# Two of sixteen query pairs multiplied as raw fp32, with other waits, buffers and fillers around the query loop

## The chip, the cores and the metric

The kernel runs on the 8 NeuronCores of one Trainium2 chip, one image of a batch of 8 on each core, with no traffic between cores. The metric is the device time in microseconds of the slowest core, for one launch. Of the kernel before, three runs were timed (428.88, 428.90 and 429.79 us), and one more execution was taken with the hardware profiler.

## The reference

The input `x` is 8 x 256 x 128 x 128 in float32. Two residual layers follow each other:

```
x = x + conv_attention(group_norm(x))     # linear attention, 4 heads of 32
x = x + dynamic_conv(group_norm(x))       # 1x1 conv, weights adapted per image

conv_attention(x):  q, k, v = qkv_w @ x          # each 128 x N, N = 16384
                    q = softmax(q, over the 32 of a head) * scale
                    k = softmax(k, over N);  v = v / N
                    context = k @ v.T            # 32 x 32 per head
                    y = conv_w @ (context @ q) + conv_b
                    y = instance_norm(y) * gamma + beta
dynamic_conv(x):    hid = silu(mean(x) @ w_se1.T)           # 16 values
                    w = w_conv + (hid @ w_se_out.T)         # 256 x 256 per image
                    out = w @ x
```

## The kernel before, in words

The 16384 positions of an image are cut into 32 chunks of 512; the 256 channels into two halves (`h`) of 128 partitions. `x_sb` holds the whole image in SBUF. All instructions are written out by hand, one stream for each engine, and joined by semaphores; an engine executes its stream in order, so a wait holds all that stands behind it. SP issues all transfers from one queue.

**Stage 1, statistics (0 to 63 us).** SP loads `x` in 19 pieces (two chunks each up to chunk 23, then one) and the last chunk in halves (lines 249 to 255). VectorE takes `bn_stats` of each chunk (line 918) as it lands, ScalarE the sums of the second half of chunks 22 to 27 (`SIDE`, lines 483 and 485). `MOST` (line 124) says how many chunks are aggregated early (28, in two instructions that stand after chunks 28 and 29, line 925); the other 4 are aggregated after the last chunk (line 934). TensorE sums over the groups (lines 661, 664, 668). `warm(n)` (line 653) issues n fillers: matmuls of the identity whose result nobody reads. An fp32 matmul is two instructions in the trace.

**Stage 2, attention (63 to 262 us).** For each chunk: k and q by the projection, exponentials, the context sum and the Gram matrix of q. The normalised q go to DRAM (`q_dram`).

**Stage 3, the query loop (265 to 317 us).** The output of attention is folded into one 256 x 128 matrix `MT`, applied to q. The loop runs over `PAIRS` = 16 pairs of chunks. A pair is loaded raw (`load_queries`, line 267; five raw buffers for pairs 0 to 9, three of them for the rest, so that the other two can take adapter weights early). It is then split into a high part (`mix_high`, the value rounded to the fp32r format that TensorE takes in one pass; pairs 0, 1, 2 and the even ones by ScalarE, line 569, the odd ones from 3 by GpSimd, line 412) and a low part (`mix_low`, the rest, always GpSimd, line 422). Split pairs lie in three slots; `mix_high` of pair n waits until pair n-3 is multiplied. TensorE multiplies high x high, high x low and low x high (`PARTS`), 12 matmuls of 512 columns a pair (line 803), into a ring of PSUM. VectorE adds the result to `x_sb` (line 1069).

ScalarE also sums the squares of the new `x_sb` for the second norm (`squares`, line 585): pairs 0 to 9 by two (`WIDE` = 5, 2048 elements an instruction, "wide"), pairs 10 to 15 singly (1024, "narrow"), each for both halves. Each square waits for the one before it (line 589), because they write the same scratch. ScalarE's order is fixed by lines 618 to 622: first half of square n, high part of pair 2n + 6, second half. Before that stand small operations on vectors (lines 594 to 614).

**Stage 4, second norm and adapted weights (317 to 335 us).** TensorE sums the squares over the groups (line 845), VectorE and GpSimd form the scale (lines 1084, 443, 444), TensorE the hidden vector (line 851), ScalarE and VectorE its silu (lines 638, 1093), and TensorE adds the adapter to the weights (line 859, 64 instructions of 256 columns, four side by side on 32 columns each). Two groups of fillers stand on this path (lines 847 and 853). The adapter weights `se_w` are loaded in 512 KB pieces into raw buffers that are free (`load_se`, lines 321 to 330).

**Stage 5, the last convolution (335 to 426 us).** 32 chunks, 12 matmuls each (line 881), added on VectorE and stored. The split of its first chunk is made by GpSimd in stage 3 (lines 438 to 441).

Of the kernel before, what the change touches and what calls it, by code (L numbers as in the profile page):

```python
# [6 lines left out]
BF16 = mybir.dt.bfloat16  # L7
ALU = mybir.AluOpType
ACT = mybir.ActivationFunctionType
# [15 lines left out]
def block_program(nc, x, x_tok, qkv_t, conv_t, vecs_in, w1_t, se1_t, se_w, out):  # L25
# [38 lines left out]
    with ctx:  # L64
# [16 lines left out]
        wT = sb("wT", [P, NH, 3 * HID])  # L81
# [32 lines left out]
        sT = sb("sT", [P, NH, P])  # L114
# [9 lines left out]
        MOST = NCH - 4  # L124
        SIDE = [MOST - 6 + 2 * n for n in range(3)]
# [24 lines left out]
        q_pairs = [pair_slots[n % 3] for n in range(PAIRS)]  # L150
# [3 lines left out]
        raw_slot = [n % 5 if n < 10 else (n - 10) % 3 for n in range(PAIRS)]  # L154
        raw_use = [raw_slot[:n + 1].count(raw_slot[n]) for n in range(PAIRS)]
        q_raw = [raw_slots[raw_slot[n]] for n in range(PAIRS)]
        raw_before = [n - 5 if n < 13 else n - 3 for n in range(PAIRS)]
        scratch = work[:, 4 * T:6 * T].bitcast(BF16).rearrange("p (c n) -> p c n", c=4)
        scratch_last = wT[:, :, :].rearrange("p h o -> p (h o)").bitcast(BF16)[:, 0:2 * T].rearrange("p (c n) -> p c n", c=2)
# [7 lines left out]
        x1_first = xt_flat[:, 0:4 * T].rearrange("p (s h n) -> p s h n", s=2, h=NH)  # L167
# [60 lines left out]
        LOWS = PAIRS + 1  # L228
# [17 lines left out]
        @block.sync  # L246
        def _(sp):
# [80 lines left out]
            load_se(1, 3)  # L328
# [15 lines left out]
        def _(pool):  # L344
# [65 lines left out]
            def mix_high(n):  # L410
                mix_high_ready(pool, n)
                gp.tensor_copy(q_pairs[n][:, :, 0, :], q_raw[n]).then_inc(mixh_pool, 1)

            def mix_low(n):
                if n < 3:
                    pool.wait_ge(mixh_act, n + 1)
                elif n % 2 == 0:
                    pool.wait_ge(mixh_act, n // 2 + 2)
                else:
                    pool.wait_ge(mixh_pool, n // 2)  # L420
                for c in ((0, 1), (1, 2)) if n == 1 else ((0, 2),):
                    gp.tensor_tensor(q_pairs[n][:, c[0]:c[1], 1, :], q_raw[n][:, c[0]:c[1], :],  # L422
                                     q_pairs[n][:, c[0]:c[1], 0, :].bitcast(F32), ALU.subtract).then_inc(mixl_ready, 1)
# [8 lines left out]
            for n in range(3, PAIRS):  # L432
                if n % 2 == 1:
                    mix_high(n)
                mix_low(n)


            pool.wait_ge(ring_full, NH * (PAIRS - 2))
# [21 lines left out]
        def _(act):  # L460
# [106 lines left out]
            def mix_high(n):  # L567
                mix_high_ready(act, n)
                sc.activation(q_pairs[n][:, :, 0, :], q_raw[n], ACT.Copy).then_inc(mixh_act, 1)
# [24 lines left out]
            act.wait_ge(a_ready, 1)  # L594
            for h in range(NH):
                sc.activation(MEANX[:, h:h + 1], DELTA[:, h:h + 1], ACT.Identity, bias=vecs[:, 0, h:h + 1])
            act.drain()
            for h in range(NH):
                sc.activation(TT[:, h:h + 1], MEANX[:, h:h + 1], ACT.Identity, scale=-1.0, bias=vecs[:, 0, h:h + 1])
                sc.activation(ADSQ[:, h:h + 1], DELTA[:, h:h + 1], ACT.Square, scale=A[:, h:h + 1])  # L600
            act.drain()
            for h in range(NH):
                sc.activation(CC[:, h:h + 1], TT[:, h:h + 1], ACT.Identity, scale=A[:, h:h + 1], bias=vecs[:, 2, h:h + 1])
                sc.activation(MEANX[:, h:h + 1], DELTA[:, h:h + 1], ACT.Identity, scale=A[:, h:h + 1], bias=meanx[:, h:h + 1])
            sc.activation(NADSQ, ADSQ, ACT.Copy, scale=-1.0)
            act.drain()
            for h in range(NH):
                ins = sc.activation(MEAN1[:, h:h + 1], CC[:, h:h + 1], ACT.Identity, bias=MEANX[:, h:h + 1])
            ins.then_inc(mean1_ready, 1)
            act.wait_ge(se1_in, 16)  # L610
            for h in range(NH):
                ins = sc.activation(se1R[:, h, :].rearrange("p (j i) -> p j i", i=JS),
                                    se1T[:, h, :][:, :, None].to_broadcast([P, J, JS]), ACT.Copy)
            ins.then_inc(se1r_ready, 1)
# [31 lines left out]
        def _(pe):  # L646
# [149 lines left out]
            def mixed(n):  # L796
                pe.wait_ge(mixl_ready, n + 1 if n == 0 else n + 1 + LOWS - PAIRS)
                for h in range(NH):
                    if n >= 2:
                        pe.wait_ge(ring_used, NH * (n - 2) + h + 1)  # L800
                    for c in range(2):
                        for m, (a, b) in enumerate(PARTS):
                            last = mm(mix_ring[n % 2 * NH + h][:, c, :], MThl[:, a, h * P:(h + 1) * P],  # L803
                                      q_pairs[n][:, c, b, :], start=(m == 0), stop=(m == len(PARTS) - 1))
                    last.then_inc(ring_full, 1)
# [41 lines left out]
            warm(5, ring[3])  # L847
# [5 lines left out]
            warm(4, ring[3])  # L853
# [42 lines left out]
        def _(dve):  # L896
# [16 lines left out]
            for n, (c0, size) in enumerate(pieces):  # L913
                dve.wait_ge(x_in[n], 16)
                for c in range(c0, c0 + size):
                    for h in range(NH):
                        if h == 0 or not SIDE[0] <= c < SIDE[0] + 2 * len(SIDE):
                            ins = v_.bn_stats(bn[:, h, c, :], x_sb[:, c, h, :])  # L918
                if n == 0:
                    ins.then_inc(shift_seen, 1)  # L920
                if MOST <= c0 < MOST + NH:
                    dve.drain()
                    if c0 - MOST == 1:
                        dve.wait_ge(side_ready, 1)
                    v_.bn_aggr(mv[:, 0, c0 - MOST, :], bn[:, c0 - MOST, 0:MOST, :].rearrange("p c s -> p (c s)"))
            dve.drain()
            v_.tensor_scalar(CC, mv[:, 0, :, 0], MORE, None, ALU.mult)
            v_.tensor_scalar(TT, mv[:, 0, :, 1], MORE, None, ALU.mult).then_inc(xmost_ready, 1)
# [227 lines left out]
```

## Time and profile before

| | us |
|---|---|
| median of 3 runs | 428.90 (428.88 to 429.79) |
| the profiled execution's own time | 428.55 |
| its span, slowest core (core 0) | 426.8 |
| spans of the 8 cores | 421.4 to 426.8 |
| TensorE busy on core 0 | 362.2 (85%) |
| VectorE | 317.5 (74%) |
| ScalarE | 276.6 (65%) |
| GpSimd | 270.3 (63%) |

The span runs from the first to the last instruction of a core; the time of an execution is a little longer (here 1.75 us). Times in rows are microseconds from the start of the span of the core that is named, on core 0 where none is. PE is TensorE (PEld its weight loads), DVE VectorE, ACT ScalarE, POOL GpSimd, SPq the queue of SyncE. Busy shares are means over stages with different limits: TensorE is busy through stages 2, 3 and 5, and has gaps in stages 1 and 4. The granted clock of TensorE is given as a share of 2.4 GHz.

### The profile page before, as it was taken

The page shows a single profiled execution, that of the slowest core. Times are in us where ns is not written, and L with a number is a line of the kernel's source. Part 1 is how long each engine was busy: PE and PEld are TensorE (multiplying, and loading weights), DVE is VectorE, ACT ScalarE, POOL GpSimd, SP SyncE. Part 2 cuts the span into 40 slices and gives each one's busy share as a digit, 9 for nine tenths or more (in the row PEclk, how much of TensorE's full clock was granted, in tenths as well). Part 3 has the DMA queues.
Part 4 walks back from the last instruction along what each step waited for, and adds up shares of the span by engine and source line. Part 5 has one row for each costly group of instructions (what it writes and reads, how often), then busy time and mean ns, then how long its engine had stood idle before and what let it go on. Part 6 is the DMA issues. An engine that isn't in the chain of part 4 may idle for free.

```text
span 426.8 us, 6188 instructions; the slowest of 8 cores (421.4 to 426.8 us)
## 1 busy us (share of the span) xinstructions
PE 362.2 (85%) x2094; PEld 310.4 (73%) x2094; DVE 317.5 (74%) x529; ACT 276.6 (65%) x477; POOL 270.3 (63%) x182
## 2 busy tenths in 40 slices
PE   0000099999999999999999999999798999999996
PEld 0000087789988999889988998777577688888885
DVE  3687576988888888888888875888750377777775
ACT  1200607999999999999999986688594244444441
POOL 2400012998899888898889888999752144444441
PEclk9999999999999999999999999999985899999999
DMA  7999956245443454335443457692740054444445
GB/s 208 321 344 339 338 189 156 85 139 147 139 116 119 149 147 115 125 134 149 138 117 117 149 152 243 165 319 74 232 147 0 2 210 188 193 196 198 198 195 199
DMA packets 24784, 73.57 MB, mean 172 GB/s; under 512 B 2608, under 2 KB 2736, under 8 KB 24496
## 3 DMA queue, kind: packets, MB, share of 16 engines
q1 hardware_dynamic: 24752, 73.17, 52.5%
q8 instruction: 17, 0.28, 0.3%
q14 instruction: 15, 0.12, 0.1%
HBM read 47.99 MB, written 26.21 MB: 174 GB/s over the span
## 4 chain that ended last, share of the span: by engine, by line
PE 67%; SPq 7%; DMA 7%; POOL 7%; ACT 5%; issue 4%; DVE 2%; DVEq 1%; ACTq 0%; POOLq 0%
PE PS L881 20%; PE PS L680 20%; SPq L250 7%; PE PS L698 6%; DMA x_sb<-x 5%; ACT wT L590 4%; PE PS L728 3%; PE PS L729 3%; PE PS L737 3%; PE PS L730 3%; PE PS L718 3%; DMA work<-q_dram 2%; PE PS L656 2%; PE PS L859 1%; POOL qhl L422 1%
## 5 line engine op out<-in xcount | busy, mean ns | idle before, releaser
L680 PE MATMUL PS<-xhl,wqk 128*128 128x512 f32 x384 | 104.6, 408 | 0.1
L881 PE MATMUL PS<-xhl,e_hl 128*128 128x512 f32 x372 | 84.6, 389 | 0.0
L881 PEld LDWEIGHTS PS<-xhl,e_hl 128*128 128x128 f32 x372 | 69.7, 188 | 14.5
L393 POOL TENSOR_TENSOR xt_hl<-xt,xt_hl 128x1024 fp32r<-128x1024 f32 x32 | 70.6, 2206 | 8.8 <-ACT xt_hl L518 8.8
L680 PEld LDWEIGHTS PS<-xhl,wqk 128*128 128x128 f32 x384 | 67.5, 189 | 11.7 <-issue 0.3
L451 POOL TENSOR_TENSOR xhl<-x_sb,xhl 128x512 fp32r<-128x512 f32 x32 | 41.5, 1298 | 51.3 <-ACT xhl L634 48.4
L401 POOL TENSOR_TENSOR work<-work,bn 128x512 f32<-128x512 f32 x32 | 58.5, 1827 | 19.8 <-DVE bn L996 19.8
L634 ACT ACTIVATE xhl<-x_sb 128x512 fp32r<-128x512 f32 x62 | 39.0, 631 | 45.2 <-PE PS L881 45.2
L656 PE MATMUL PS<-ident 128*128 128x128 f32 x96 | 17.3, 341 | 53.9 <-DMA x_sb<-x 53.9
L1113 DVE SCALAR_TENSOR_TENSOR x_sb<-PS,sm,x_sb 128x512 f32<-128x512 f32 x64 | 45.8, 751 | 21.1 <-PE PS L881 21.0
L656 PEld LDWEIGHTS PS<-ident 128*128 128x128 f32 x96 | 15.7, 248 | 53.9 <-issue 53.9
L1069 DVE SCALAR_TENSOR_TENSOR x_sb<-PS,sm,x_sb 128x1024 f32<-128x1024 f32 x32 | 41.1, 1284 | 10.6 <-PE PS L803 8.1
L918 DVE BATCH_NORM_STATS2 bn<-x_sb 128x6 f32<-128x512 f32 x56 | 34.9, 680 | 15.8 <-DMA x_sb<-x 15.7
L518 ACT ACTIVATE xt_hl<-xt 128x1024 fp32r<-128x1024 f32 x32 | 33.9, 1060 | 14.4 <-PE PS L730 14.4
L406 POOL TENSOR_TENSOR qhl<-work,qhl 128x512 fp32r<-128x512 f32 x32 | 41.4, 1295 | 0.7 <-ACT qhl L534 0.7
L901 DVE TENSOR_TENSOR xhl<-x_sb,xhl 128x1024 fp32r<-128x1024 f32 x30 | 35.4, 1179 | 2.8 <-ACT xhl L471 2.8
L728 PE MATMUL PS<-xt_hl,e_hl 128*128 128x258 f32 x128 | 36.4, 284 | 0.3
L729 PE MATMUL PS<-xt_hl,e_hl 128*128 128x256 f32 x128 | 36.1, 282 | 0.0
L730 PE MATMUL PS<-xt_hl,e_hl 128*128 128x258 f32 x128 | 35.9, 280 | 0.0
L698 PE MATMUL PS<-ident,work 128*128 128x128 f32 x256 | 33.2, 272 | 0.6 <-DVE work L986 0.6
L471 ACT ACTIVATE xhl<-x_sb 128x1024 fp32r<-128x1024 f32 x32 | 33.3, 1044 | 0.0
L981 DVE TENSOR_REDUCE qm<-PS 128x16 f32<-128x512 f32 x32 | 22.1, 691 | 11.7 <-PE PS L698 11.6
(195 smaller groups left out, 717.9 us busy)
## 6 DMA issues: line engine op xcount, KB each, us to landing
xt<-x_tok SPq DMA_DIRECT2D x32, 512.0 KB, 4.2
x<-x_sb SPq DMA_DIRECT2D x31, 512.0 KB, 2.6
x_sb<-x SPq DMA_DIRECT2D x12, 1024.0 KB, 21.7
q_dram<-work SPq DMA_DIRECT2D x32, 256.0 KB, 2.3
xt<-q_dram SPq DMA_DIRECT2D x8, 512.0 KB, 5.2
work<-q_dram SPq DMA_DIRECT2D x8, 512.0 KB, 5.9
x_sb<-x SPq DMA_DIRECT2D x7, 512.0 KB, 20.2
work<-se_w SPq DMA_DIRECT2D x4, 512.0 KB, 6.2
```

The lines of the kernel that those rows point to most:

```text
L393: gp.tensor_tensor(xt_hl[:, :, S1C:S1C + C], xt_v[:, g % 2, :, :], xt_hl[:, :, 0:C].bitcast(F32), ALU.subtract).then_inc(xtl_ready, 1)
L401: gp.tensor_tensor(q4, q4, qinv[:, u, :].rearrange("p (t e) -> p t e", e=HEADS)[:, :, :, None] .to_broadcast([P, NT, HEADS, DH]), ALU.mult ...
L406: gp.tensor_tensor(qhl_tok[:, u, :, 1, :], q_tok[:, u, :, :], qhl_tok[:, u, :, 0, :].bitcast(F32), ALU.subtract).then_inc(ql_ready, 1)
L451: gp.tensor_tensor(xhl[:, b, 1, h, :], x_sb[:, n, h, :], xhl[:, b, 0, h, :].bitcast(F32), ALU.subtract).then_inc(x1l_pool, 1)
L656: mm(dst[:, 0:P], ident[:, :], ident[:, :], start=True, stop=True)
L680: last = mm(dst, wqk[:, a, h, w * HID:(w + 1) * HID], xhl[:, g % 2, b, h, :], start=(n == 0), stop=(n == len(PARTS) * NH - 1))
L698: last = transpose(dst[:, t * P:(t + 1) * P], src[:, t * P:(t + 1) * P], ident[:, :])
L728: mm(ps_S, e_hl[:, t, 0, :], high, start=(t == 0), stop=False)
L729: mm(ps_S[:, 0:C], e_hl[:, t, 0, :], low, start=False, stop=False)
L730: last = mm(ps_S, e_hl[:, t, 1, :], high, start=False, stop=(t == NT - 1))
L881: last = mm(ring[n % 2 * NH + o], WS[:, a, h, o * P:(o + 1) * P], parts[:, b, h, :], start=(h == 0 and m == 0), stop=(h == NH - 1 and m == ...
L1113: v_.scalar_tensor_tensor(x_sb[:, n, o, :], ring[n % 2 * NH + o], DD[:, o:o + 1], x_sb[:, n, o, :], ALU.add, ALU.add).then_inc(ring_used, 1)
```

## The change

- Statistics: `MOST` goes from 28 to 22; the early aggregation of both halves stands after chunk 27, the late one takes 10 chunks and now waits for `side_ready`. TensorE's first ten fillers wait for chunk 30 instead of 29, and the eight that followed the early sum are gone.
- Query loop: pairs 5 and 10 (`NATIVE`) are not split. TensorE multiplies their raw fp32 buffer by the fp32 `MT`, 4 matmuls a pair. The other 14 (`SPLIT`) go through the three slots and the alternation of engines by their number among themselves.
- Raw buffers: five to the end (`raw_slot = n % 5`); a load waits for the low part, or the native product, of the pair five before it. The adapter loads come after the last query load.
- Squares: the narrow ones write into two scratch regions (in `wide`, which now holds `wT` and `sT`), and from the second narrow pair on wait for the square before the last one only.
- The small vector operations and the copy of `se1R` move from ScalarE to GpSimd, after its last low part. The first chunk's split goes to `qhl`.
- Stage 4 fillers: 5 become 2, and 4 become 1.

```diff
-        MOST = NCH - 4
-        SIDE = [MOST - 6 + 2 * n for n in range(3)]
+        MOST = NCH - 10
+        SIDE = [MOST + 2 * n for n in range(3)]
...
-        q_pairs = [pair_slots[n % 3] for n in range(PAIRS)]
+        NATIVE = (5, 10)
+        SPLIT = [n for n in range(PAIRS) if n not in NATIVE]
+        q_pairs = [pair_slots[k % 3] for k in range(len(SPLIT))]
...
-        raw_slot = [n % 5 if n < 10 else (n - 10) % 3 for n in range(PAIRS)]
+        raw_slot = [n % 5 for n in range(PAIRS)]
...
-        scratch_last = wT[:, :, :].rearrange("p h o -> p (h o)").bitcast(BF16)[:, 0:2 * T].rearrange("p (c n) -> p c n", c=2)
+        scratch_last = [wide[:, h * T:(h + 1) * T].bitcast(BF16).rearrange("p (c n) -> p c n", c=2) for h in range(NH)]
...
+        def lows(n):
+            return SPLIT.index(n) + 1 + (n >= 1)
...
-            engine.wait_ge(q_in[raw_slot[n]], 16 * raw_use[n])
+            engine.wait_ge(q_in[raw_slot[SPLIT[n]]], 16 * raw_use[SPLIT[n]])
             if n >= 3:
-                engine.wait_ge(ring_full, NH * (n - 2))
+                engine.wait_ge(ring_full, NH * (SPLIT[n - 3] + 1))
...
                 if n >= 5:
-                    sp.wait_ge(mixl_ready, raw_before[n] + 1 + LOWS - PAIRS)
+                    if n - 5 in NATIVE:
+                        sp.wait_ge(ring_full, NH * (n - 4))
+                    else:
+                        sp.wait_ge(mixl_ready, lows(n - 5))
...
-                if n == 13:
-                    load_se(0, 0)
-                    load_se(0, 1)
-            sp.wait_ge(mixl_ready, 14 + LOWS - PAIRS)
-            load_se(1, 2)
-            sp.wait_ge(mixl_ready, 15 + LOWS - PAIRS)
-            load_se(0, 3)
-            sp.wait_ge(mixl_ready, 16 + LOWS - PAIRS)
-            load_se(1, 3)
+
+            for low_of, h, k in ((11, 0, 3), (12, 1, 3), (13, 0, 0), (14, 0, 1), (15, 1, 2)):
+                sp.wait_ge(mixl_ready, lows(low_of))
+                load_se(h, k)
...
-            for n in range(3, PAIRS):
+            for n in range(3, len(SPLIT)):
                 if n % 2 == 1:
                     mix_high(n)
                 mix_low(n)
 
 
+            gp.tensor_tensor(AD, A, DELTA, ALU.mult)
+            step(gp.tensor_tensor(TT, vecs[:, 0, :], DELTA, ALU.add))
...
+            gp.tensor_tensor(MEAN1, CC, MEANX, ALU.add).then_inc(mean1_ready, 1)
+            pool.wait_ge(se1_in, 16)
+            gp.tensor_copy(se1R[:, :, :].rearrange("p h (j i) -> p (h j) i", i=JS),
+                           se1T[:, :, :].rearrange("p h j -> p (h j)")[:, :, None].to_broadcast([P, NH * J, JS])).then_inc(se1r_ready, 1)
             pool.wait_ge(ring_full, NH * (PAIRS - 2))
...
-                if n + h >= 1:
-                    act.wait_ge(sq_done, NH * n + h)
-                sc.activation(scratch if pairs[1] == 2 else scratch_last, x_sb[:, 2 * pairs[0]:2 * sum(pairs), h, :], ACT.Square,
+                earlier = NH * n + h - (n > WIDE)
+                if earlier >= 1:
+                    act.wait_ge(sq_done, earlier)
+                sc.activation(scratch if pairs[1] == 2 else scratch_last[h], x_sb[:, 2 * pairs[0]:2 * sum(pairs), h, :], ACT.Square,
...
-                if 2 * n + 6 < PAIRS:
+                if 2 * n + 6 < len(SPLIT):
                     mix_high(2 * n + 6)
                 squares(n, 1)
...
-            pe.wait_ge(x_in[-2], 16)
-            warm(10)
             pe.wait_ge(xmost_ready, 1)
             mm(ps_gmean, group[:, :], CC, start=True, stop=False)
-            warm(8)
+            pe.wait_ge(x_in[-1], 16)
+            warm(10)
             pe.wait_ge(xstat_ready, 1)
...
-                pe.wait_ge(mixl_ready, n + 1 if n == 0 else n + 1 + LOWS - PAIRS)
+                if n in NATIVE:
+                    pe.wait_ge(q_in[raw_slot[n]], 16 * raw_use[n])
+                else:
+                    pe.wait_ge(mixl_ready, lows(n))
...
+                        if n in NATIVE:
+                            last = mm(mix_ring[n % 2 * NH + h][:, c, :], MT[:, h * P:(h + 1) * P], q_raw[n][:, c, :],
+                                      start=True, stop=True)
+                            continue
...
-            warm(5, ring[3])
+            warm(2, ring[3])
...
-            warm(4, ring[3])
+            warm(1, ring[3])
...
-                if MOST <= c0 < MOST + NH:
+                if c0 + size == MOST + 2 * len(SIDE):
                     dve.drain()
-                    if c0 - MOST == 1:
-                        dve.wait_ge(side_ready, 1)
-                    v_.bn_aggr(mv[:, 0, c0 - MOST, :], bn[:, c0 - MOST, 0:MOST, :].rearrange("p c s -> p (c s)"))
...
+                    for h in range(NH):
+                        v_.bn_aggr(mv[:, 0, h, :], bn[:, h, 0:MOST, :].rearrange("p c s -> p (c s)"))
+                    dve.drain()
...
             dve.drain()
+            dve.wait_ge(side_ready, 1)
             for h in range(NH):
                 ins = v_.bn_aggr(mv[:, 1, h, :], bn[:, h, MOST:NCH, :].rearrange("p c s -> p (c s)"))
```

## Rows read from the trace of the kernel before

**Rows 1.** Spans and mean granted clock of cores.
```profile
core 0: 426.8 us, clock 0.979
...
core 2: 426.1 us, clock 0.988
core 3: 421.7 us, clock 0.988
```

**Rows 2.** Chain of waits, core 0, 290 to 345 us: start, duration, what.
```profile
306.05 2.09 ACT work L590 x2
...
322.90 1.25 ACT wT L590 x2
...
324.78 2.34 PE PS L656 x10
...
327.76 1.92 PE PS L656 x8
329.68 5.70 PE PS L859 x64
```

**Rows 3.** Timeline of ScalarE (start, duration, instruction): core 0, then core 3's.
```profile
305.09 1.06 ACT L569 ACTIVATE qhl<-work 128x1024 fp32r<-128x1024 f32 x1 [5.08 <-DMA work<-q_dram]
...
308.22 1.15 ACT L590 ACTIVATE wT<-x_sb,sm 128x1024 bf16<-128x1024 f32 x1
...
301.94 1.06 ACT L569 ACTIVATE qhl<-work 128x1024 fp32r<-128x1024 f32 x1 [2.73 <-DMA work<-q_dram]
```

**Rows 4.** Timeline of the query loop, core 0; the last line from pair 4's end.
```profile
271.54 2.42 POOL L422 TENSOR_TENSOR xhl<-work,xhl 128x1024 fp32r<-128x1024 f32 x1
...
275.73 5.50 DVE L1069 SCALAR_TENSOR_TENSOR x_sb<-PS,sm,x_sb 128x1024 f32<-128x1024 f32 x4 [0.30 <-PE PS L803]
...
276.93 2.97 PE L803 MATMUL PS<-xt_hl,wqk 128*128 128x512 f32 x12
...
277.39 2.44 POOL L422 TENSOR_TENSOR qhl<-xt,qhl 128x1024 fp32r<-128x1024 f32 x1
...
279.28 0.62 PE L803 MATMUL PS<-xt_hl,wqk 128*128 128x512 f32 x2
```

**Rows 5.** Timeline of TensorE after the loop, core 0.
```profile
316.26 1.11 PE L837 MATMUL PS<-w1T,ident 128*128 128x256 f32 x4
317.20 2.07 PE L845 MATMUL PS<-convT,group 128*128 128x2 f32 x18
```

**Rows 6.** Core 0's stretch (all engines, PEclk, DMA, GB/s); core 3's chain.
```profile
329.60:333.40 3.80, 3.80 (x37) 1.79 (x40) 0.00 (x0) 0.08 (x1) 1.86 (x2) 0.50 0.02 4
...
326.41 3.59 PE PS L859 x64
```

**Rows 7.** Timeline of ScalarE in stage 1, core 0.
```profile
44.83 1.06 ACT L483 ACTIVATE work<-x_sb 128x1024 bf16<-128x1024 f32 x1 [29.57 <-DMA x_sb<-x]
...
45.89 1.13 ACT L485 ACTIVATE work<-x_sb,ctxm 128x1024 bf16<-128x1024 f32 x1
```

**Rows 8.** Timeline of GpSimd and VectorE in stage 4, core 0.
```profile
325.82 0.20 POOL L444 TENSOR_TENSOR sm<-sm 128x2 f32<-128x2 f32 x1
...
328.54 0.35 DVE L1093 TENSOR_SCALAR sT<-spots,convT 128x128 f32<-128x128 f32 x1
```

**Rows 9.** Stage 1, core 0: fillers, mean's product, chunk 30's load and landing.
```profile
53.90 4.17 PE L656 MATMUL PS<-ident 128*128 128x128 f32 x20 [53.90 <-DMA x_sb<-x]
...
60.32 0.30 PEld L664 LDWEIGHTS PS<-mv,group 128*128 128x128 f32 x2
...
L250 SPq DMA_DIRECT2D x_sb<-x x1: 1148/1148/1148, 37.3 to 37.3; - x1
...
DMA to landing us min/median/max: 18.7/18.7/18.7
```

**Rows 10.** Line 803, one group of core 0 and of core 2.
```profile
L803 PE MATMUL PS<-xhl,wqk x72: 391/397/628, 265.2 to 315.7; 128*128 128x512 f32 x72
...
L803 PE MATMUL PS<-xhl,wqk x72: 390/397/503, 265.7 to 315.4; 128*128 128x512 f32 x72
```

More of the change, by code:

```diff
@@ L79, in block_program @@
         powers = sb("powers", [P, NH])
-        wT = sb("wT", [P, NH, 3 * HID])
+        wide = sb("wide", [P, NH * 3 * HID + NH * P])
+        wT = wide[:, 0:NH * 3 * HID].rearrange("p (h o) -> p h o", h=NH)
+        sT = wide[:, NH * 3 * HID:].rearrange("p (h c) -> p h c", h=NH)
         WB = wT[:, :, 0:C]
@@ L113, in block_program @@
         vbias = sb("vbias", [P, P])
-        sT = sb("sT", [P, NH, P])
         ctxm = sb("ctxm", [P, P])
@@ L153, in block_program @@
                      xt[:, 1, :].rearrange("p (c n) -> p c n", c=2)] + raw_slots[1:]
-        raw_slot = [n % 5 if n < 10 else (n - 10) % 3 for n in range(PAIRS)]
+        raw_slot = [n % 5 for n in range(PAIRS)]
         raw_use = [raw_slot[:n + 1].count(raw_slot[n]) for n in range(PAIRS)]
         q_raw = [raw_slots[raw_slot[n]] for n in range(PAIRS)]
-        raw_before = [n - 5 if n < 13 else n - 3 for n in range(PAIRS)]
         scratch = work[:, 4 * T:6 * T].bitcast(BF16).rearrange("p (c n) -> p c n", c=4)
-        scratch_last = wT[:, :, :].rearrange("p h o -> p (h o)").bitcast(BF16)[:, 0:2 * T].rearrange("p (c n) -> p c n", c=2)
+        scratch_last = [wide[:, h * T:(h + 1) * T].bitcast(BF16).rearrange("p (c n) -> p c n", c=2) for h in range(NH)]
         se_0 = work[:, :].rearrange("p (j o) -> p j o", j=J)
@@ L165, in se_sb @@
             return se_0[:, j, :] if h == 0 else se_1[j // (J // 2)][:, j % (J // 2), :]
-        x1_first = xt_flat[:, 0:4 * T].rearrange("p (s h n) -> p s h n", s=2, h=NH)
+        x1_first = qhl[:, :, :].rearrange("p u n -> p (u n)").rearrange("p (s h n) -> p s h n", s=2, h=NH)
         PS = ctx.enter_context(nc.psum_tensor("PS", [P, 8, T], F32))
@@ L227, in block_program @@
         MIXED = NH * PAIRS
-        LOWS = PAIRS + 1
+        def lows(n):
+            return SPLIT.index(n) + 1 + (n >= 1)
         WIDE = 5
@@ L411, in mix_high @@
                 mix_high_ready(pool, n)
-                gp.tensor_copy(q_pairs[n][:, :, 0, :], q_raw[n]).then_inc(mixh_pool, 1)
+                gp.tensor_copy(q_pairs[n][:, :, 0, :], q_raw[SPLIT[n]]).then_inc(mixh_pool, 1)
             def mix_low(n):
@@ L421, in mix_low @@
                 for c in ((0, 1), (1, 2)) if n == 1 else ((0, 2),):
-                    gp.tensor_tensor(q_pairs[n][:, c[0]:c[1], 1, :], q_raw[n][:, c[0]:c[1], :],
+                    gp.tensor_tensor(q_pairs[n][:, c[0]:c[1], 1, :], q_raw[SPLIT[n]][:, c[0]:c[1], :],
                                      q_pairs[n][:, c[0]:c[1], 0, :].bitcast(F32), ALU.subtract).then_inc(mixl_ready, 1)
@@ L435, in _ @@
                 mix_low(n)
+            gp.tensor_tensor(AD, A, DELTA, ALU.mult)
+            step(gp.tensor_tensor(TT, vecs[:, 0, :], DELTA, ALU.add))
+            gp.tensor_tensor(MEANX, meanx[:, :], AD, ALU.add)
+            gp.tensor_tensor(ADSQ, AD, AD, ALU.mult)
+            step(gp.tensor_tensor(TT, vecs[:, 0, :], TT, ALU.subtract))
+            gp.tensor_scalar(NADSQ, ADSQ, -1.0, None, ALU.mult)
+            step(gp.tensor_tensor(CC, TT, A, ALU.mult))
+            step(gp.tensor_tensor(CC, CC, vecs[:, 2, :], ALU.add))
+            gp.tensor_tensor(MEAN1, CC, MEANX, ALU.add).then_inc(mean1_ready, 1)
+            pool.wait_ge(se1_in, 16)
+            gp.tensor_copy(se1R[:, :, :].rearrange("p h (j i) -> p (h j) i", i=JS),
+                           se1T[:, :, :].rearrange("p h j -> p (h j)")[:, :, None].to_broadcast([P, NH * J, JS])).then_inc(se1r_ready, 1)
             pool.wait_ge(ring_full, NH * (PAIRS - 2))
@@ L568, in mix_high @@
                 mix_high_ready(act, n)
-                sc.activation(q_pairs[n][:, :, 0, :], q_raw[n], ACT.Copy).then_inc(mixh_act, 1)
+                sc.activation(q_pairs[n][:, :, 0, :], q_raw[SPLIT[n]], ACT.Copy).then_inc(mixh_act, 1)
             mix_high(0)
@@ L587, in squares @@
                 act.wait_ge(ring_used, NH * (sum(pairs) - 1) + h + 1)
-                if n + h >= 1:
-                    act.wait_ge(sq_done, NH * n + h)
-                sc.activation(scratch if pairs[1] == 2 else scratch_last, x_sb[:, 2 * pairs[0]:2 * sum(pairs), h, :], ACT.Square,
+                earlier = NH * n + h - (n > WIDE)
+                if earlier >= 1:
+                    act.wait_ge(sq_done, earlier)
+                sc.activation(scratch if pairs[1] == 2 else scratch_last[h], x_sb[:, 2 * pairs[0]:2 * sum(pairs), h, :], ACT.Square,
                               scale=float(N) ** -0.5, bias=NB[:, h:h + 1], accum_out=sq_cols[n][:, h:h + 1]).then_inc(sq_done, 1)
             mix_high(2)
[L594 to L614, printed above, removed]
             mix_high(4)
@@ L801, in mixed @@
                     for c in range(2):
+                        if n in NATIVE:
+                            last = mm(mix_ring[n % 2 * NH + h][:, c, :], MT[:, h * P:(h + 1) * P], q_raw[n][:, c, :],
+                                      start=True, stop=True)
+                            continue
                         for m, (a, b) in enumerate(PARTS):
                             last = mm(mix_ring[n % 2 * NH + h][:, c, :], MThl[:, a, h * P:(h + 1) * P],
-                                      q_pairs[n][:, c, b, :], start=(m == 0), stop=(m == len(PARTS) - 1))
+                                      q_pairs[SPLIT.index(n)][:, c, b, :], start=(m == 0), stop=(m == len(PARTS) - 1))
                     last.then_inc(ring_full, 1)
@@ L920, in _ @@
                     ins.then_inc(shift_seen, 1)
-                if MOST <= c0 < MOST + NH:
+                if c0 + size == MOST + 2 * len(SIDE):
                     dve.drain()
-                    if c0 - MOST == 1:
-                        dve.wait_ge(side_ready, 1)
-                    v_.bn_aggr(mv[:, 0, c0 - MOST, :], bn[:, c0 - MOST, 0:MOST, :].rearrange("p c s -> p (c s)"))
-            dve.drain()
-            v_.tensor_scalar(CC, mv[:, 0, :, 0], MORE, None, ALU.mult)
-            v_.tensor_scalar(TT, mv[:, 0, :, 1], MORE, None, ALU.mult).then_inc(xmost_ready, 1)
+                    for h in range(NH):
+                        v_.bn_aggr(mv[:, 0, h, :], bn[:, h, 0:MOST, :].rearrange("p c s -> p (c s)"))
+                    dve.drain()
+                    v_.tensor_scalar(CC, mv[:, 0, :, 0], MORE, None, ALU.mult)
+                    v_.tensor_scalar(TT, mv[:, 0, :, 1], MORE, None, ALU.mult).then_inc(xmost_ready, 1)
             for h in range(NH):
```

## The prediction

> **What bounds the kernel now.** I began with the spans of the cores [rows 1]: one program, yet they differ by 5 us, and the slowest core sets the time, so the change is worth what it takes off the late cores. The chain of waits of core 0 [rows 2] shows where they part: from 306 to 324 us it runs through ScalarE's squares, twelve of them behind each other at a pitch of (322.90 - 308.22) / 11 = 1.335 us, then through 10 and 8 filler instructions of TensorE, then through 5.70 us of the adapter sum (line 859). ScalarE's timeline [rows 3] gives the reason for the lateness: the squares stand in program order behind the high part of pair 14, which on core 0 starts at 305.09 after 5.08 us of waiting for a query load, and on core 3 at 301.94 after 2.73 us. In the loop itself [rows 4] GpSimd sets the pace, 277.39 - 271.54 = 5.85 us for two pairs. But TensorE is right behind: ten matmuls take 279.28 - 276.93, so 0.235 each and 2.82 us a split pair; VectorE needs 5.50 / 2 = 2.75.
>
> **The change, part by part.**
>
> *Two native pairs.* GpSimd loses two low parts of 2.4 us and one high part; ScalarE one high part. That takes some 6 us off GpSimd's share of the loop, which no longer sets its pace; TensorE is late next. A native pair is 4 true fp32 products, two instructions each, of 512 columns. No row shows that width. Four fp32 instructions of 256 columns took 317.20 - 316.26 = 0.94 us [rows 5], 0.235 each, so 0.47 for 512 and 3.76 a pair; the lower end is line 859, where four run side by side, 3.59 / 64 = 0.056, so one takes 4 x 0.056 = 0.224, 512 columns 0.45, and a pair 8 x 0.45 = 3.59 [rows 6]. I take the middle, 3.68, against 2.82: the gain on GpSimd is paid for with 2 x 0.86 us on TensorE.
>
> The Trainium skill's "FP8 and Floating Point Precision" (TensorE Precision Notes) says that true fp32 takes four passes through the array; by that estimate a native pair is 16 passes against 12, 16 x 0.235 = 3.76, and the sum below would be 0.2 us higher.
>
> *ScalarE's queue, the part that decides.* With 14 split pairs the last ScalarE high part (pair 14, split number 12) stands after the square of pairs 6 and 7, first half. Its slot still comes free only when pair 11 is multiplied. Pair 4 starts at 276.93 [rows 4]; from there to the end of pair 11 lie six split and two native pairs, 6 x 2.82 + 2 x 3.68 = 24.3, plus 0.25 to land: 301.4 us. The load of pair 14 is now issued near 290 with no adapter weights ahead of it, so the wait for data goes: 305.1 becomes 301.4 on core 0. But three wide squares now stand behind it where one stood: 0.97 + 3 x 2.17 (308.22 - 306.05 [rows 2, 3]) = 7.5 us, until 308.9. So two of them, 4.3 us, take back what the load gave.
>
> *Squares without lag.* Ten of the twelve narrow squares no longer wait for the one before. Ends: nothing gained, 1.335; or the 1.06 at which the statistics' activation follows an equal one unheld, which is its own duration, 45.89 - 44.83 [rows 7]. The square's own duration is 1.15 [rows 3], and I take that: 1.33 + 10 x 1.15 + 1.25 for the last = 14.1. The squares end at 323.0 instead of 322.90 + 1.25 = 324.15. That is 1.1 us on core 0; on core 3, which waited less, they end about 1 us later than now.
>
> *Moved small steps.* Nine tiny operations (0.20 each, as in [rows 8]) and a 256-column copy go from ScalarE to GpSimd behind the last low part. ScalarE gains nothing: it waits for pair 1's product anyway. On GpSimd they cost some 3 us; the cover is TensorE's last pair and then the squares, some 10 us. The first chunk's split comes as much later and is needed only after the adapter sum. Without that cover 3 us would be on the path.
>
> *Loads.* The queue of SP now holds each query load for the low part (or native product) five pairs earlier. By the count above, pair 15's waits for native pair 10 until near 298.3, with 6 us until GpSimd wants it; the adapter loads stand behind. If it lands 8 us later, pair 15 slips half a microsecond, hidden by the squares. All adapter weights are asked for by 309 and used near 327. Fewer stalls on VectorE's side cost nothing: its last addition ends near 314, two microseconds behind TensorE's last pair and nine ahead of the squares.
>
> *Fillers.* The path from the last square to the adapter sum runs over VectorE, GpSimd (ends 326.02 [rows 8]) and back, but TensorE comes to its next product only after its fillers, at 327.12 by the chain; and the weights are ready at 328.54 + 0.35 = 328.89, while the sum starts at 329.68. Shorter fillers return about 0.6 and 0.6: the stretch 324.15 to 329.68 becomes 4.3.
>
> *Clock.* Between them TensorE now idles. What is at stake [rows 6]: on core 0 the granted clock is 0.50 (1.2 of 2.4 GHz) from 329.60 to 333.40 and the adapter sum takes 5.70; on core 3 it takes 3.59. So the extra is 2.1 on core 0 and none on core 3, though both ran all fillers. Ends without most of them: 0, and twice the rate for all of it, 3.6. I take 2.6 for the latest core, nearer to core 0, because its fillers did not bring the clock back in time either.
>
> *Start.* The aggregation over 22 chunks falls into VectorE's wait for chunk 28, but TensorE now starts its ten fillers on chunk 30, which lands at 37.3 + 18.7 = 56.0 us [rows 9], not on chunk 29. They take 4.0 to 4.4 (20 instructions from 53.90, 4.17), so the mean's product starts at 60.0 to 60.5 against 60.32. What VectorE saves (two aggregations of 0.9 us in the queue ahead of the last statistics) ends in front of that. I take -0.2, ends -0.5 and +0.7 (a half-rate clock under the six fillers after it).
>
> *The sum.* Before, the adapter sum ended at 335.38 on core 0 and 91.4 us followed. After, on core 0: 323.0 - 0.2 + 4.3 + 3.59 + 2.6 + 91.4 = 424.7. Core 2, whose loop begins 0.5 us later (265.7 against 265.2 [rows 10]): 425.1. Core 3 would end near 424, later than now: squares +1, fillers -1.2, clock +2.6, start -0.2. Eight cores meet, and the slowest falls from 426.8 to 425.1, by 1.7 us. The profiled execution took 428.55 us with a span of 426.8; it is 0.35 under the median of 428.9. From the median: 427.2.
>
> **The rivals.** *Squares still held.* The narrow squares keep 1.335, since each reads its accumulator out before the next; then 1.85 more, 429.1, no change. For it: 0.10 us of issue stands between them even now. Against: [rows 7].
>
> *Slower: the clock stays low.* Place: the adapter sum and the first matmuls of the last convolution. Price: half of the time at low clock. At 2.6 I have 5.2 us of it; if it came back only 12 us after the sum's first matmul, inside the convolution, the extra is 6 and the time 430.6. It is slower from 10.3 us on. For it: half-rate until 333.40 on core 0. Against: there it came back 3.8 us after the sum's first matmul, and the work behind is dense.
>
> The Trainium skill's "TensorE: Matmul & The Clock Gate" (HAM oscillation) says that idle gaps between bursts put TensorE back to half rate, which speaks against taking fillers out; the trace agrees so far, since there is such a stretch even with them [rows 6].
>
> *Much faster: the squares do keep up.* If ScalarE were not held, the narrow squares would end with VectorE, near 316, 7 us earlier: 420. Against: the order of its queue, where pair 14's high part stands ahead of three wide squares. This is also the rival in which the change does what its words say; by my working the lag stays.
>
> **How the numbers follow.** A measurement of this kernel tells about 0.2% (0.86 us) from no change. Forecast, 425.5 to 428.0: 0.58. Much faster: 0.07. Held squares 0.15, and other sums within 0.2% (428.0 to 429.8; native pairs dear, start late) 0.11. Slower 0.09. So faster 0.65, same 0.26, slower 0.09. All good ends together give 423.5, all bad 430.7; 8 in 10 are 425.4 to 429.0.
>
> **What would show it.** Pair 14's high part near 301 without a wait for DMA; native pairs of 3.6 to 3.8 us with TensorE unbroken from 276 to 312; squares at 1.15; last square near 323 on core 0; spans of all cores within 2 us; the adapter sum at 5 us or more on most cores. Squares ending by 318 or a native pair under 3.4 would make it wrong.

## The result, and the profile after

The changed kernel takes 425.88 us (median of 4 runs, 425.66 to 425.99) against 428.89: a ratio of 0.9924 with a 95% interval of 0.9907 to 0.9941, so 3.0 us less where 1.7 were forecast. The profiled execution took 425.66 us with a span of 424.0; core 0 is still the slowest, and the cores now lie within 2.7 us of each other, where 5.4 us lay between them before [rows 1]. In three of the experiments below (e7, e9, e10) cores were granted a clock of 0.81 over long stretches, so their times aren't set beside the others, and e4, e6 and e8 had single executions more than ten microseconds above their rest (two in e4, one each in e6 and e8), which are left out of the times and ratios given for them.

Spans of cores after, to hold against [rows 1]: core 0 lost 2.8 us, core 2 as much, core 3 only 0.4.

```profile
core 0: 424.0 us, clock 0.983
...
core 2: 423.3 us, clock 0.983
core 3: 421.3 us, clock 0.984
```

The chain of waits of core 0 (start, duration, what) answers to [rows 2]. It runs through the same squares, from the high part of pair 14 on; no fillers (L651) stand in it any more, and the adapter sum (now line 860) takes 6.04 us for 5.70.

```profile
300.66 0.04 ACT xhl L584
...
301.62 2.09 ACT work L606 x2
...
320.75 1.33 ACT wide L606 x3
...
322.13 0.60 PE PS L846 x2
...
326.29 6.04 PE PS L860 x64
332.33 2.95 PE PS L882 x12
```

ScalarE's timeline, core 0, answers to [rows 3]. Pair 14's high part starts 4.4 us sooner than before and waits for TensorE (the slot of pair 11), no longer for a transfer. Behind it stand three wide squares, 2.185 us apart, then the narrow ones: the first two 1.33 apart, the others 1.13 to 1.15.

```profile
300.66 1.06 ACT L584 ACTIVATE xhl<-work 128x1024 fp32r<-128x1024 f32 x1 [3.20 <-PE PS L804]
301.62 1.99 ACT L606 ACTIVATE work<-x_sb,sm 128x2048 bf16<-128x2048 f32 x1
...
303.80 2.01 ACT L606 ACTIVATE work<-x_sb,sm 128x2048 bf16<-128x2048 f32 x1
...
305.99 2.00 ACT L606 ACTIVATE work<-x_sb,sm 128x2048 bf16<-128x2048 f32 x1
...
308.18 1.15 ACT L606 ACTIVATE wide<-x_sb,sm 128x1024 bf16<-128x1024 f32 x1
...
309.51 1.15 ACT L606 ACTIVATE wide<-x_sb,sm 128x1024 bf16<-128x1024 f32 x1
...
310.66 1.14 ACT L606 ACTIVATE wide<-x_sb,sm 128x1024 bf16<-128x1024 f32 x1
```

TensorE's timeline in the loop, core 0, answers to [rows 4, 5]. Each row begins where the one before hands over: a split pair is 279.50 - 276.68 = 2.82 us, native pair 5 with the split pair behind it 285.72 - 279.50 = 6.22, so the native pair costs 3.40. The row's own 3.59 holds the pipeline's end of the last instruction.

```profile
276.68 2.97 PE L804 MATMUL PS<-xt_hl,wqk 128*128 128x512 f32 x12
279.50 3.59 PE L800 MATMUL PS<-xt,MT 128*128 128x512 f32 x8
282.53 3.36 PE L804 MATMUL PS<-qhl,wqk 128*128 128x512 f32 x12
285.72 2.98 PE L804 MATMUL PS<-xhl,wqk 128*128 128x512 f32 x12
```

Stretches of core 0 (busy time of PE, PEld, DVE, ACT and POOL, then granted clock, DMA share, GB/s) answer to [rows 6]. The clock is already at 0.50, the lower of the two levels, four microseconds before the last square's end, and comes back only near the end of the adapter sum.

```profile
318.00:322.00 4.00, 2.26 (x9) 1.88 (x9) 0.00 (x0) 4.00 (x9) 0.00 (x0) 0.50 0.00 0
322.00:326.30 4.30, 3.28 (x14) 2.72 (x14) 1.05 (x6) 1.28 (x4) 0.92 (x2) 0.50 0.01 2
...
329.00:331.00 2.00, 2.00 (x27) 0.85 (x23) 0.48 (x1) 0.47 (x1) 0.00 (x0) 0.50 0.00 0
331.00:332.30 1.30, 1.30 (x25) 0.58 (x17) 0.00 (x0) 0.00 (x0) 0.00 (x0) 0.93 0.00 0
```

The start of TensorE, core 0, answers to [rows 9]: the fillers begin at 55.31, and the mean's product follows them at 59.74, where it stood at 60.32.

```profile
55.31 4.63 PE L651 MATMUL PS<-ident 128*128 128x128 f32 x20 [1.81 <-DMA x_sb<-x]
59.74 0.42 PE L658 MATMUL PS<-mv,group 128*128 128x2 f32 x2
```

GpSimd's timeline, core 0: behind the small steps that it took over and the first chunk's split it waits 9.59 us for the end of the squares, so these steps cost nothing.

```profile
322.99 0.72 POOL L458 TENSOR_TENSOR sm<-sm,powers 128x2 f32<-128x2 f32 x1 [9.59 <-DVE sm L1085]
```

### The profile page after: what moved, and what is told of

The parts are those of the page before. It is cut to its first block, busy times and chain, and to the rows that moved or that the text cites. A ratio compares the mean times of both kernels' runs of the same rounds, so it can differ in the third digit from the quotient of the medians.

```text
span 424.0 us, 6101 instructions; the slowest of 8 cores (421.3 to 424.0 us)
## 1 busy us (share of the span) xinstructions
PE 358.4 (85%) x2058; PEld 305.8 (72%) x2058; DVE 317.5 (75%) x529; ACT 271.0 (64%) x461; POOL 266.3 (63%) x189
## 4 chain that ended last, share of the span: by engine, by line
PE 76%; SPq 8%; DMA 5%; ACT 4%; issue 3%; POOL 2%; DVE 1%; DVEq 0%; ACTq 0%; POOLq 0%
PE PS L882 21%; PE PS L674 20%; SPq L255 8%; PE PS L804 7%; PE PS L692 6%; DMA x_sb<-x 5%; PE PS L722 3%; PE PS L723 3%; PE PS L731 3%; PE PS L724 3%; PE PS L712 3%; PE PS L800 2%; PE PS L651 2%; ACT work L606 1%; PE PS L860 1%
## 5 line engine op out<-in xcount | busy, mean ns | idle before, releaser
L902 DVE TENSOR_TENSOR xhl<-x_sb,xhl 128x1024 fp32r<-128x1024 f32 x30 | 35.4, 1180 | 2.8 <-ACT xhl L486 2.8
```

## The experiments

The cores start the query loop at times up to 2.8 us apart, so one number is read from every trace: on a core, from the first matmul of the loop to the start of the last square's readout (the ACTIVATION_READ_ACCUMULATOR behind it). On core 0 these lines are, before and then after:

```profile
265.22 3.06 PE L803 MATMUL PS<-xhl,wqk 128*128 128x512 f32 x12
323.95 0.19 ACT L590 ACTIVATION_READ_ACCUMULATOR wT<-x_sb,sm 128x1 f32 x1
...
264.99 3.05 PE L804 MATMUL PS<-xhl,wqk 128*128 128x512 f32 x12
321.89 0.19 ACT L606 ACTIVATION_READ_ACCUMULATOR wide<-x_sb,sm 128x1 f32 x1
```

Within a kernel the number agrees between cores to 0.1 us, but for the kernel before and e6, whose loads came late on some cores, one core of e4 (52.81), and e9 and e10, which ran the loop at 0.81. Each ratio is to the kernel before as timed on the same chip.

| kernel | core 0 | core 3 | time against before (95%) |
|---|---|---|---|
| before | 323.95 - 265.22 = 58.73 | 320.81 - 264.44 = 56.37 | 1 |
| after | 321.89 - 264.99 = 56.90 | 320.16 - 263.21 = 56.95 | 0.9924 (0.9907 to 0.9941) |
| e1, squares held | 322.31 - 263.38 = 58.93 | 323.36 - 264.44 = 58.92 | 0.9991 (0.9977 to 1.0005) |
| e3, all split | 315.84 - 263.62 = 52.22 | 316.13 - 263.88 = 52.25 | 0.9836 (0.9814 to 0.9858) |
| e4, queue order | 315.64 - 263.11 = 52.53 | 317.11 - 264.57 = 52.54 | 0.9847 (0.9822 to 0.9872) |
| e5, loads alone | 320.49 - 266.21 = 54.28 | 319.82 - 265.57 = 54.25 | 0.9886 (0.9872 to 0.9900) |
| e7, all split, order | 315.00 - 264.94 = 50.06 | 314.41 - 264.36 = 50.05 | not comparable |

**e1, the squares held again.** From the changed kernel:

```diff
-                earlier = NH * n + h - (n > WIDE)
+                earlier = NH * n + h
```

> The changed kernel, with each narrow square again waiting for the one before it. Theory (ScalarE is behind from the first high part to the last square, so every pause between squares reaches the end): the pitch of ten narrow squares goes from 1.13 back to 1.335, 10 x 0.2 = 2.0 us, last square near 324.1 on core 0, 427.9 us in all. Rival (the squares are paced by VectorE's additions, so that ScalarE has slack): the pitch grows but the time stays at 425.9, within 0.4.

428.04 us, ratio 0.9991 (0.9977 to 1.0005); the narrow squares stand 1.335 apart and the last one comes 2.0 us later on every core. The theory holds: ScalarE has no slack behind the last high part, and without this part the change as a whole would have won nothing that can be measured.

**e2, the fillers put back.**

```diff
-            warm(2, ring[3])
+            warm(5, ring[3])
             pe.wait_ge(se1r_ready, 1)
...
-            warm(1, ring[3])
+            warm(4, ring[3])
```

> The changed kernel with five and four filler instructions behind the last square instead of two and one. Theory (they only keep TensorE from its next product and don't bring its clock back): the stretch from the last square to the adapter sum grows from 4.2 to 5.4 us, the sum still takes 5 to 6 us on core 0, 427.1 us in all. Rival (the low clock under the adapter sum, 6.04 us on core 0 against 3.59 at full clock, comes from taking the fillers out): with them the sum takes 3.6 to 4 us on all cores and the time falls to 425 or less.

425.48 us, ratio 0.9931 (0.9908 to 0.9955), the same as without them (0.9924). Neither side had it. TensorE, core 0:

```profile
321.93 2.48 PE L651 MATMUL PS<-ident 128*128 128x128 f32 x10
...
324.92 2.05 PE L651 MATMUL PS<-ident 128*128 128x128 f32 x8
326.90 2.78 PE L860 MATMUL PS<-work,wide 128*32 128x256 f32 x32
```

The sum does start later behind the last readout (326.90 - 321.24 = 5.66 us against 326.29 - 321.89 = 4.40), but its first 32 instructions take 2.78 us instead of the 3.64 of the changed kernel, and on four of the eight cores 1.93. From the last readout to the first product of the convolution the eight cores take 9.43 us in the mean with the fillers, 9.73 without. The fillers bring the clock back sooner and cost about as much as they return.

**e3, all sixteen pairs split.**

```diff
-        NATIVE = (5, 10)
+        NATIVE = ()
...
-        x1_first = qhl[:, :, :].rearrange("p u n -> p (u n)").rearrange("p (s h n) -> p s h n", s=2, h=NH)
+        x1_first = xt_flat[:, 0:4 * T].rearrange("p (s h n) -> p s h n", s=2, h=NH)
```

> The changed kernel with all sixteen query pairs in split parts (the first chunk's split goes back to the second slot, as in the kernel before). Theory (the native pairs win nothing, since what held the squares back was the data wait of pair 14's high part, and now the order of ScalarE's queue): the loop takes 5.85 us for two pairs, pair 14's high part starts at 300 to 301.5, with one wide square behind it and not three, so the last square ends 4.3 us sooner less one more high part of 0.97: 3 to 4 us less, 422 to 423 us. Rival (GpSimd is then so late that pair 14's high part comes at 304 or later, as it did on core 0 before): the last square ends where it does now or later, 426 to 428 us.

421.42 us, ratio 0.9836 (0.9814 to 0.9858): where they stand, the native pairs cost some 4 us. ScalarE, core 0:

```profile
298.98 1.06 ACT L584 ACTIVATE qhl<-work 128x1024 fp32r<-128x1024 f32 x1 [0.60 <-PE PS L804]
299.94 1.99 ACT L606 ACTIVATE work<-x_sb,sm 128x2048 bf16<-128x2048 f32 x1
...
302.11 1.15 ACT L606 ACTIVATE wide<-x_sb,sm 128x1024 bf16<-128x1024 f32 x1
```

Pair 14's high part starts 298.98 - 263.62 = 35.4 us into the loop, with the native pairs 300.66 - 264.99 = 35.7, so the loop itself goes at the same pace. But one wide square stands behind it and not three: 2 x 2.185 + 0.3 = 4.7, the difference of the table.

**e4, native pairs kept, high parts moved down ScalarE's queue.**

```diff
+            HIGH_BEFORE = {0: 6, 4: 12}
+            HIGH_BEHIND = {1: 8, 2: 10}
             for n in range(SQUARES):
                 squares(n, 0)
-                if 2 * n + 6 < len(SPLIT):
-                    mix_high(2 * n + 6)
+                if n in HIGH_BEFORE:
+                    mix_high(HIGH_BEFORE[n])
                 squares(n, 1)
+                if n in HIGH_BEHIND:
+                    mix_high(HIGH_BEHIND[n])
```

> The changed kernel with three high parts moved one or two squares down in ScalarE's queue: split numbers 8, 10 and 12 stand behind the second square of pairs 2 and 3, behind the second of pairs 4 and 5, and behind the first of pairs 8 and 9. Theory (the lag of the squares comes from high parts that wait for their slot while squares that could run stand behind them; 3.80 and 3.20 us of ScalarE's idle time in the loop are such waits): two wide squares fewer stand behind pair 14's high part, the last square ends 4.3 us sooner, near 317.8 on core 0, 421.6 us in all. Rival (ScalarE's work bounds the stretch whatever its order, or the high parts come late for GpSimd and stretch the loop by as much): within 0.8 of 425.9.

421.71 us, ratio 0.9847 (0.9822 to 0.9872). The last square comes 4.4 us sooner, as the theory said, and most of it arrives in the time (by the ratios 3.3 us, by the medians 4.2). The order of one engine's queue was nearly the whole price of the native pairs, 4.4 us of the 4.7 in the table. ScalarE, core 0:

```profile
298.78 1.06 ACT L584 ACTIVATE xhl<-work 128x1024 fp32r<-128x1024 f32 x1 [1.62 <-PE PS L808]
299.75 1.98 ACT L606 ACTIVATE work<-x_sb,sm 128x2048 bf16<-128x2048 f32 x1
...
301.92 1.15 ACT L606 ACTIVATE wide<-x_sb,sm 128x1024 bf16<-128x1024 f32 x1
```

**e5, the kernel before with the loads alone changed.**

```diff
-        raw_slot = [n % 5 if n < 10 else (n - 10) % 3 for n in range(PAIRS)]
+        raw_slot = [n % 5 for n in range(PAIRS)]
...
-        raw_before = [n - 5 if n < 13 else n - 3 for n in range(PAIRS)]
+        raw_before = [n - 5 for n in range(PAIRS)]
...
-                if n == 13:
-                    load_se(0, 0)
-                    load_se(0, 1)
...
+            for low_of, h, k in ((11, 0, 3), (12, 1, 3), (13, 0, 0), (14, 0, 1), (15, 1, 2)):
+                sp.wait_ge(mixl_ready, low_of + 2)
+                load_se(h, k)
```

> The kernel before with the loads alone changed: five raw buffers to the end, the adapter weights asked for behind the last query load. Squares, fillers, start and the sixteen split pairs stay as they were. Theory (the data wait of pair 14's high part, 5.08 us on core 0, was what held the squares back): the high part starts near 301 on every core, one wide square stands behind it, the late cores lose 3.5 to 4 us and the time falls by 3.5 to 4.5 us, to about 424.5. Rival (the load is late for another reason than the adapter weights ahead of it, or these come too late for the adapter sum in their turn): less than 1.5 us.

424.07 us, ratio 0.9886 (0.9872 to 0.9900): the largest single gain, larger than the whole change. Whether the fifth buffer or the later adapter loads did it isn't separated. ScalarE's row for pair 14, core 0 (line 563), has lost its 5.08 us of waiting for a load [rows 3]:

```profile
301.61 1.06 ACT L563 ACTIVATE qhl<-work 128x1024 fp32r<-128x1024 f32 x1 [0.62 <-PE PS L797]
302.58 1.99 ACT L584 ACTIVATE work<-x_sb,sm 128x2048 bf16<-128x2048 f32 x1
...
304.75 1.15 ACT L584 ACTIVATE wT<-x_sb,sm 128x1024 bf16<-128x1024 f32 x1
```

**e6, the kernel before with the start alone changed** (22 chunks aggregated in the gap, the ten fillers on the last piece, the eight behind them gone, as in the diff of the change).

> The kernel before with the start alone changed: aggregation over 22 chunks in the gap, TensorE's ten fillers on the last chunk piece. Theory of the prediction: TensorE's fillers set the mean's product, so the time falls by 0.2 us (-0.5 to +0.7). Rival (VectorE's last statistics end 1.3 to 1.5 us sooner, and that is what the start was bound by): the loop starts 0.8 us or more sooner on the median core and the time falls by 0.8 to 1.5 us.

428.34 us, ratio 0.9987 (0.9975 to 0.9999), about 0.6 us less, though the interval goes from next to nothing to 1.1. On the median core VectorE ends its last aggregation 1.4 us sooner (58.1 for 59.5), but the mean's product, behind the fillers, comes only 0.9 sooner (59.2 for 60.2), and so does the loop: 264.1 instead of 265.0 (264.2 in the changed kernel; 265.4 in e5, which has the old start). By the loop's start this lies between the two sides; the time alone doesn't separate 0.2 from 0.9.

**e7, all pairs split, each ScalarE high part behind both squares of its place.**

```diff
                 squares(n, 0)
-                if 2 * n + 6 < len(SPLIT):
-                    mix_high(2 * n + 6)
                 squares(n, 1)
+                if 2 * n + 6 < len(SPLIT):
+                    mix_high(2 * n + 6)
```

> All sixteen pairs split (as the run named for that, 421.4 us) with each high part of ScalarE moved behind the second square of its two instead of between them. Theory (ScalarE still idles 0.6 us ahead of each of four high parts while a square could run, 2.4 us, and GpSimd has 1.5 us of slack for each high part): the last square ends 2 to 2.4 us sooner, TensorE's twenty small products in front of the last ones become the next bound, 1.5 to 2 us less, 419.5 to 420. Rival (GpSimd gets its high parts later by as much and the loop stretches): within 0.6 of 421.4, or more.

431.8 us, for a reason that neither side had: in the profiled execution the granted clock of cores 0, 1, 4 and 5 stood at 0.81 from 330 us to the end, and in each of the others two to six cores have the same mean clock as these (0.945 to 0.948, the rest 0.987 to 0.992). Stretches of core 0, columns as above:

```profile
325.00:330.00 5.00, 5.00 (x26) 4.29 (x27) 2.32 (x6) 1.51 (x3) 1.29 (x1) 0.96 0.00 0
330.00:335.00 5.00, 5.00 (x21) 4.17 (x20) 3.77 (x6) 1.89 (x3) 2.05 (x2) 0.81 0.52 210
...
365.00:370.00 5.00, 5.00 (x21) 4.16 (x20) 3.09 (x5) 2.13 (x4) 2.39 (x2) 0.81 0.52 210
```

The squares did what the theory says, 2.2 us sooner than in e3, and the loop didn't stretch (46.97 us from its first matmul to the end of its last, as in e3). From the loop's first matmul to the convolution's first product, before any core fell to 0.81, the eight cores take 60.7 us in the mean, in e3 62.2: some 1.5 of the 2.2 us arrive there. What is left of them in the time isn't settled.

**e8, all pairs split, TensorE kept busy up to the adapter sum.** From e3:

```diff
                     pe.wait_ge(ring_used, MIXED)
-                    warm(2, ring[3])
+                    warm(6, ring[3])
...
-            warm(2, ring[3])
+            warm(6, ring[3])
             pe.wait_ge(se1r_ready, 1)
...
-            warm(1, ring[3])
+            warm(6, ring[3])
```

> All sixteen pairs split (421.4 us) with fillers enough to leave no gap on TensorE from the last pair to the adapter sum at full clock: six, six and six where two, two and one stood. Theory (the clock falls because TensorE idles between the last pair and the adapter sum, and it stays up if it does not): the adapter sum takes 3.6 to 4 us instead of 6, nothing else is later, 419 to 419.5. Rival (the clock falls all the same, and fillers at half rate stand ahead of the next products): 422 to 423.

420.14 us, ratio 0.9804 (0.9786 to 0.9823): about 1.4 us less than e3 by the two ratios, though their intervals overlap, and the fastest of all; like e3, e4 and e5 it is faster than the changed kernel as well as the one before. TensorE on core 0, where the clock was still down under the last fillers, and then on core 1, where it had come back:

```profile
322.29 2.80 PE L651 MATMUL PS<-ident 128*128 128x128 f32 x12
325.03 1.93 PE L860 MATMUL PS<-work,wide 128*32 128x256 f32 x32
...
319.93 1.58 PE L651 MATMUL PS<-ident 128*128 128x128 f32 x12
321.44 1.93 PE L860 MATMUL PS<-work,wide 128*32 128x256 f32 x32
```

The sum runs at full clock on both, but on core 0 the fillers themselves took 2.80 us, nearly all of it at the lower level, and the start slipped: its convolution begins 10.4 us behind the last readout, as in e3 and the changed kernel, core 1's after 8.5 and those of the other six after 8.5 to 8.7. So seven cores went the theory's way and one the rival's. But the theory's reason didn't hold: the clock didn't stay up on any core. It fell for 6.8 us on core 0 and for 3.4 on the others, on core 1 while TensorE was busy throughout by the profile's count, behind twenty instructions of two columns each (its timeline, then its stretches, columns as in e7):

```profile
312.39 2.47 PE L846 MATMUL PS<-convT,group 128*128 128x2 f32 x20
...
311.00:315.00 4.00, 3.98 (x33) 3.74 (x31) 1.80 (x6) 4.00 (x8) 2.70 (x2) 1.00 0.57 207
315.20:318.40 3.20, 3.20 (x17) 3.20 (x17) 0.16 (x1) 2.53 (x6) 0.20 (x1) 0.50 0.00 0
```

What the added fillers changed is that it was back before the sum began.

**e9 and e10, the two mends together:** e7 with the fillers of e8, and e4 with them.

> All sixteen pairs split, high parts moved down, fillers six, six and six. On undisturbed cores the moved high parts gave spans of 415.2 to 418.3 us. Theory (the earlier end of the squares and the clock kept up through the adapter sum add): spans of 414 to 416 us, 418 to 419 us in all, and no core at a granted clock of 0.81 in the last convolution if that fall hung on the chance of the run. Rival (the fall to 0.81 from about 330 us to the end on some cores belongs to this order of the work): 430 us again, with some cores at a mean clock of 0.95.

> The changed kernel, its two native pairs kept, with both mends: the three high parts moved down in ScalarE's queue (422.4 us by itself) and fillers six, six and six. Theory (the native pairs cost only by the order of ScalarE's queue; TensorE's end of the loop is the same with them or without): 420 to 420.5 us, level with the all-split kernel with the same fillers (420.2). Rival (native pairs cost in the loop as well): 422 or more.

431.39 and 434.04 us, on a chip where the kernel before took 436.04. There the cores were granted 0.81 already in the query loop, all eight of e9's profile and, with short returns, all eight of e10's (core 0 of e9, columns as above):

```profile
240.00:260.00 20.00, 19.70 (x144) 18.01 (x142) 14.14 (x28) 16.93 (x33) 16.95 (x11) 1.00 0.55 166
280.00:300.00 20.00, 20.00 (x78) 16.63 (x77) 16.21 (x14) 16.52 (x17) 19.44 (x12) 0.81 0.67 191
```

So neither question is answered: whether e9 would pass e8 stays open, and so does e10's, whether the fillers help the native kernel as well.

## Why the prediction was right, step by step

**Direction and mechanism held.** The parts add up on core 0, from the loop's first matmul to the last readout: before 58.73; loads -4.45 (e5); squares unheld -2.03 (e1 against after); native pairs +4.68 (after against e3); together 56.93, and 56.90 was measured. On core 3, whose load came late by less, the loads give -2.12, and the whole is +0.6. The prediction had its squares end "about 1 us later than now": measured from its loop's start they do end 0.6 later, but that loop started 1.23 us sooner (263.21 for 264.44), so they ended 0.65 sooner (320.16 for 320.81). The slowest core won, which is what the time shows.

**ScalarE's queue.** "Two of them, 4.3 us, take back what the load gave": e3 and e4 measure 4.7 and 4.4. High part at 301.4 forecast, 300.66 found; the squares keep lagging, the last one ending 9 us behind VectorE, and the rival in which they keep up didn't come.

**Native pair.** Mis-sized: 3.68 taken, bounds 3.59 to 3.76, 3.40 measured, outside the bounds and near the 3.4 named as the point of failure. Both bounds came from short instructions of 256 columns; 512 columns cost less than twice that. Two pairs make 0.5 us. The Trainium skill ("FP8 and Floating Point Precision", TensorE Precision Notes) counts four passes for true fp32, by which a pair, at a split product's 0.235 us a pass, would take an estimated 3.76; the trace has 3.40 us, which is 0.21 for each of sixteen passes, and can't show how many there are.

**Squares.** 1.15 taken, 1.13 to 1.15 found; the rival "still held" (1.335) is out, and e1 shows what it would have cost.

**Start.** Mis-sized: 0.2 us forecast; e6 gives 0.6 in the time (next to nothing to 1.1), 0.9 on the median core. The fillers were to begin at 56.0 and began at 55.31 on core 0, and core 2, which was to be the slowest at 425.1 with its loop at 265.5, started it at 264.48. This and the native pairs are most of the missing 1.3 us.

**Fillers and clock.** Here a step failed, though the sum didn't show it. The stretch behind the last square came out as forecast (326.29 - 322.08 = 4.2 for 4.3) and so did the clock's extra (6.04 - 3.59 = 2.45 for 2.6). On core 3 the sum took 4.93 us, an extra of 1.3: the 2.6 booked for that core too was double. And "its fillers did not bring the clock back in time either" was read from core 0 alone, and the cut of 1.2 us against 0.5 more of low clock was booked as a gain. e2 shows the two cancel. On core 0 the stretch from the last readout to the convolution did fall, from 11.4 us to 10.4, but in e2, with the fillers in, it is 10.1 at most on any core: it gets that short without the cut of the fillers. What shortened it stays open, and that these terms came out on core 0 is in part luck. The slower rival needed the low clock to last into the convolution; on no core of the profile did it.

**Signs that missed.** The native pair at 3.6 to 3.8 us; the last square near 323 on core 0, which ended at 322.1; the spans within 2 us, which lie within 2.7; and core 3 near 424, whose 421.3 comes from the sooner start and the smaller extra of the clock.

## What to carry to other kernels

An engine that works a fixed queue can pay for the place of a waiting instruction more than for its own length: ask what ready work stands behind it, and move the wait down before taking work off anybody. Here two pairs of native products took 6 us off GpSimd, whose pace wasn't what ended the stretch, and lost 4.7 because the renumbering put a waiting high part two squares further up in ScalarE's queue; the same change without them is some 4 us better, and with them moved down the queue nearly as much. To judge a change of many parts, measure from a common event on each core to the last link of the chain; the parts then add up to a few hundredths of a microsecond even where the spans scatter by two.

## What the runs showed of the hardware

The granted clock has a value between its two levels, 0.81. In e7's profile cores 0, 1, 4 and 5 went to it near 329 us and stayed there to the end of the convolution, while cores 2, 3, 6 and 7 did the same work at 1.00. In e9's profile all eight cores stood at it over 280 to 300 us, and in e10's for most of that time; both ran on a chip on which the kernel before, too, has mean clocks of 0.94 to 0.97 in most of its executions, where they are 0.98 to 0.99 elsewhere. In the profiles of the other kernels the same loop (265 to 300 us) and the same convolution (340 to 415 us) ran on all eight cores at 1.00. The Trainium skill ("TensorE: Matmul & The Clock Gate", The HAM clock gate) tells of a third clock of 13/16 that a current limit gives a whole die under load; the 0.81 agrees in size, but most profiles here show the same work on all cores without it, and in e7 it took two cores of each die and left the others. What calls it up isn't settled here.
